# Rank counts that start at the first positions, and scatter blocks moved from a projection to the rank stage

## The chip, the cores and the metric

One core of a Trainium2 chip. The metric is the device time of one execution in microseconds (us), median of the runs shown. The engines are TensorE (PE, with its weight loads PEld), VectorE (DVE), ScalarE (ACT), GpSimd (POOL) and SyncE (SP).

## The reference

The program is a graph network over 6250 nodes (49 tiles of 128) with two attention stages over edge lists, two mixtures of experts and a weighted edge sum. What matters here is one hidden task inside it: edges arrive in an arbitrary order and have to be laid out in DRAM ordered by their node, so that a segment sum or a segment maximum becomes a walk over neighbours. In the reference these are lines such as

```python
amax = jax.ops.segment_max(alpha, node, num_segments=num_nodes)
asum = jax.ops.segment_sum(alpha, node, num_segments=num_nodes)
...
e_max = jax.ops.segment_max(e, dst, num_segments=M)
```

For each edge the kernel needs its place in the ordered list: the first position of its node, plus the number of earlier edges with the same node. This is the "rank".

## The kernel before

**Ranks by products.** Edges are held as 128 partitions by columns; eight columns (`GROUPS = 8`) are one turn. A node number is split into a tile (0 to 48) and a number inside the tile (0 to 127), and VectorE makes one-hot matrices of both (`hot_tile`, `hot_local`, `make_hot`, lines 289 and 291). There are two loops. The first loop counts: for each turn TensorE adds `hot_local` times `hot_tile` of each group into `ps_run`, one histogram [128 x 49] per group (`update`, line 389). From the histograms VectorE works out `first` (first position of each node) and `group_first` (the same for each of the eight groups), and splits it into three bf16 pieces `first_parts` (`split3`, four VectorE instructions, lines 1338 to 1341). `ps_run` is then cleared by a product with zeros (`group`, line 408), so that running counts start at zero.

**The second loop** places the edges, turn by turn. In each turn:

- VectorE makes the one-hots of the turn after next (lines 289, 291);
- TensorE turns `hot_local` over (`flip`, eight transposes, line 395), restores the running counts from their bf16 halves `run_hi` and `run_lo` and adds the new turn to them (`update`, lines 386, 387, 389);
- ScalarE copies the turned one-hots (line 460), then the high half of the counts (line 463); VectorE makes the low half (`rest`, line 355);
- TensorE looks up, for each of the eight columns, `first_parts` (three products, line 443), `run_hi`, `run_lo` (line 445) and the edges before this one in the column (line 446), all summed in `ps_place`; then it compares numbers inside the next turn (`equals`, lines 401, 403) and ScalarE masks that (line 467);
- VectorE multiplies `ps_place` by `hot_tile` and sums it into the places (`pick`, lines 360, 363). Its queue then holds the next one-hots.

This code exists twice. `NodeRank` ("the rank stage") ranks the 131072 edges of the last attention, 1024 columns in 128 turns. `EdgeStream` ("the edge stream") ranks the 106250 edges, 832 columns in 104 turns (of which the lookups are lines 1010, 1012, 1013 and the pick lines 917 and 919), and besides makes a record of each edge and has GpSimd scatter the records to `by_src` (line 787), eight scatters a turn. Its VectorE waits in each turn (line 914) until the scatters from two turns ago have landed, since they read the buffers that it is about to fill.

**The scatters to `by_dst`.** An independent job, `to_dst_order`, scatters 896 columns of records to `by_dst`, one indirect DMA per column from GpSimd's queue, in 56 blocks of 16 (`Stream.gpsimd`, line 1298). No stage before the hyperedge sum reads `by_dst`, so the blocks are laid beside other stages: blocks 0 to 2 beside the edge softmax, 3 and 4 beside `by_step`, 5 to 16 beside the projection `node0` and 17 to 55 beside the rank stage. Each stage is a block of the program: all engines, GpSimd too, have to end before the next begins, and GpSimd ends when its scatters have landed. Within a block the queues only meet at semaphores.

Of the kernel before, what the change touches and what calls it, by code (L numbers as in the profile page):

```python
# [27 lines left out]
P = 128  # L28
# [209 lines left out]
class NodeRank:  # L238
# [5 lines left out]
    def __init__(self, k, name, key, slot, start_i, end_i, some):  # L244
# [26 lines left out]
        self.group_first = k.sb("group_first", [P, GROUPS, NJ])  # L271
        self.first_parts = k.sb("first_parts", [P, GROUPS, 3, NJ], BF16)
        self.picked = k.sb("picked", [P, GROUPS, NJ])
# [20 lines left out]
    def vector(self, dve):  # L294
# [48 lines left out]
        for g in range(1, GROUPS):  # L343
            link(dve.tensor_tensor(self.group_first[:, g, :], self.group_first[:, g - 1, :], self.hist[:, g - 1, :],
                                   ALU.add))
        split3(dve, link, self.group_first[:, :, :], self.first_parts, self.hist[:, :, :])
        dve.sem_inc(self.cleared, 1)
# [33 lines left out]
    def tensor(self, pe):  # L381
        k, per = self.k, self.per

        def update(b, alone=True):
            if alone:
                pe.matmul(self.run, k.ident16[:, :], self.run_hi[b][:, :, :], start=True, stop=False)
                pe.matmul(self.run, k.ident16[:, :], self.run_lo[b][:, :, :], start=False, stop=False)
            for g in range(GROUPS):
                ins = pe.matmul(self.run[:, g, :], self.hot_local[b][:, g, :], self.hot_tile[b][:, g, :],
                                start=False, stop=alone and g == GROUPS - 1)  # L390
            return ins
# [32 lines left out]
        pe.wait_ge(self.cleared, 2)  # L424
        group(True, True).then_inc(self.offset, 1)
        pe.wait_ge(self.hot, 2 * per + 2)
# [4 lines left out]
        def body(i, last):  # L431
            for b in (0, 1):
                if not (last and b == 1):
                    pe.wait_ge(self.hot, i * 4 + (2 * per + 2 * b + 4))
                    flip(1 - b)
                pe.wait_ge(self.fine, i * 2 + (b + 1))
                update(b).then_inc(self.updated, 1)
                pe.wait_ge(self.earlier, i * 2 + (b + 1))
                pe.wait_ge(self.taken, i * 2 + (b + 1))
                for g in range(GROUPS):  # L440
                    own = self.local_hot[b][:, g, :]
                    for n in range(3):
                        pe.matmul(self.found[:, g, :], own, self.first_parts[:, g, n, :], start=n == 0, stop=False)
                    for part in (self.run_hi[b], self.run_lo[b]):
                        pe.matmul(self.found[:, g, :], own, part[:, g, :], start=False, stop=False)
                    ins = pe.matmul(self.found[:, g, :], self.before_me[b][:, g, :], self.hot_tile[b][:, g, :],
                                    start=False, stop=True)
                ins.then_inc(self.placed, 1)
                if not (last and b == 1):
                    pe.wait_ge(self.turned, i * 2 + (b + 2))  # L450
                    equals(1 - b)
# [246 lines left out]
class EdgeStream:  # L698
# [6 lines left out]
    def __init__(self, k, keys, hyper_parts, by_src, start_i, degree, tile_src, tile_dst):  # L705
# [38 lines left out]
        self.group_first = k.sb("group_first", [P, GROUPS, NJ])  # L744
        self.first_parts = k.sb("first_parts", [P, GROUPS, 3, NJ], BF16)
        self.picked = k.sb("picked", [P, GROUPS, NJ])
# [74 lines left out]
    def vector(self, dve):  # L821
# [63 lines left out]
        for g in range(1, GROUPS):  # L885
            link(dve.tensor_tensor(self.group_first[:, g, :], self.group_first[:, g - 1, :], self.hist[:, g - 1, :],
                                   ALU.add))
        split3(dve, link, self.group_first[:, :, :], self.first_parts, self.hist[:, :, :])

# [55 lines left out]
    def tensor(self, pe):  # L945
        k = self.k

        def update(b, alone=True):
            if alone:
                pe.matmul(self.run, k.ident16[:, :], self.run_hi[b][:, :, :], start=True, stop=False)  # L950
                pe.matmul(self.run, k.ident16[:, :], self.run_lo[b][:, :, :], start=False, stop=False)
            for g in range(GROUPS):
# [38 lines left out]
        pe.wait_ge(self.cleared, 2)  # L991
        group(True, True).then_inc(self.cleared, 1)
        pe.wait_ge(self.hot, TURNS + 1)
        equals(0)

        def body(i, last):
            for b in (0, 1):
# [9 lines left out]
                for g in range(GROUPS):  # L1007
                    own = self.local_hot[b][:, g, :]
                    for n in range(3):
                        pe.matmul(self.found[:, g, :], own, self.first_parts[:, g, n, :], start=n == 0, stop=False)  # L1010
                    for part in (self.run_hi[b], self.run_lo[b]):
                        pe.matmul(self.found[:, g, :], own, part[:, g, :], start=False, stop=False)
                    ins = pe.matmul(self.found[:, g, :], self.before_me[b][:, g, :], self.hot_tile[b][:, g, :],
                                    start=False, stop=True)
# [832 lines left out]
def graph_network(nc, x, src, dst, edge_weight, attr, w_gnn, att, wr, br, w1, b1, g1, be1, m1, v1, w2, b2, g2, be2,  # L1847
# [3 lines left out]
    with stack:  # L1851
# [92 lines left out]
        with k.scope():  # L1944
# [3 lines left out]
            with k.scope():  # L1948
                prob = k.sb("prob", [P, STEPS, H0])
                to_hyper = k.sb("to_hyper", [P, STEPS], I32)  # L1950
                with k.scope():
# [3 lines left out]
                    with k.scope():  # L1955
                        soft = EdgeSoftmax(k, by_src, first_src, rec, hyper_slot, prob, (local, ew), to_dst)
                        with nc.Block() as block:
# [25 lines left out]
                    project(k, "node0", k.X, NB, BT, scale, shift, w_gnn, F, table=node_h,  # L1983
                            beside=lambda pool: to_dst_order.gpsimd(pool, 5, 12))
                    slot_gat = k.sb("slot_gat", [P, GC], I32)
                    with k.scope():
                        ranks = NodeRank(k, "rank_gat", edge_index[1, :], slot_gat, start_gat, end_gat, some_gat)
                        with nc.Block() as block:
# [5 lines left out]
                            @block.gpsimd  # L1994
                            def _(pool):
                                to_dst_order.gpsimd(pool, 17, STEPS // 16 - 17)

# [727 lines left out]
```

## Time and profile before

| what | value |
|---|---|
| median of three runs | 10598.7 us (10592.91 to 10601.69) |
| the profiled execution, its own time | 10603.98 us |
| its span, first to last instruction | 10602.0 us |
| PE busy | 5325.8 us, 50% of the span |
| DVE busy | 5290.3 us, 50% |
| POOL busy | 6878.8 us, 65% |
| ACT busy | 1187.6 us, 11% |
| mean granted TensorE clock | 0.723 of full speed |

The stages run one behind the other, so the shares over the span say little. For each stage one has to ask which engine ends it. Times of the trace are from the first instruction: the edge stream's second loop runs from about 480 to 1684 us, `by_step` ends at about 2081 us, the projection `node0` and its scatters follow, and the rank stage runs from 2337 to 3442 us. In a row of the timeline, "[0.60 <-PE ps_place L446]" says that the engine had been idle for 0.60 us and what released it; "issue" is a pause of the queue itself.

### The profile page before, as it was taken

The page shows a single profiled execution, that of the slowest core. Times are in us where ns is not written, and L with a number is a line of the kernel's source. Part 1 is how long each engine was busy: PE and PEld are TensorE (multiplying, and loading weights), DVE is VectorE, ACT ScalarE, POOL GpSimd, SP SyncE. Part 2 cuts the span into 40 slices and gives each one's busy share as a digit, 9 for nine tenths or more (in the row PEclk, how much of TensorE's full clock was granted, in tenths as well). Part 3 has the DMA queues.
Part 4 walks back from the last instruction along what each step waited for, and adds up shares of the span by engine and source line. Part 5 has one row for each costly group of instructions (what it writes and reads, how often), then busy time and mean ns, then how long its engine had stood idle before and what let it go on. Part 6 is the DMA issues. An engine that isn't in the chain of part 4 may idle for free. (4 is left out here: it accounts for less than half of the span.)

```text
span 10602.0 us, 123289 instructions
## 1 busy us (share of the span) xinstructions
PE 5325.8 (50%) x34145; PEld 3998.9 (38%) x34377; DVE 5290.3 (50%) x12105; ACT 1187.6 (11%) x1986; POOL 6878.8 (65%) x6550
## 2 busy tenths in 40 slices
PE   3355551114666455545555479996255553777500
PEld 2244441113555333333333355553244443444300
DVE  4866666618444566666666623332266663222114
ACT  1011110101333000000000023331100000112100
POOL 0177772477771677767777647777477773677772
PEclk8566655555777677767777679998677775888755
DMA  2022221000000333323333310000133332222214
GB/s 108 15 50 48 50 50 44 12 17 1 1 1 4 105 89 90 89 82 91 90 91 90 72 35 1 1 1 1 42 100 101 100 100 25 64 42 45 41 17 128
DMA packets 389632, 565.06 MB, mean 53 GB/s; under 512 B 167023, under 2 KB 273742, under 8 KB 387790
## 3 DMA queue, kind: packets, MB, share of 16 engines
q0 software_dynamic: 250752, 361.10, 14.1%
q1 hardware_dynamic: 106802, 170.09, 5.2%
q10 hardware_dynamic: 31900, 32.09, 0.9%
q14 instruction: 138, 1.13, 0.0%
q8 instruction: 40, 0.66, 0.0%
HBM read 476.22 MB, written 90.87 MB: 53 GB/s over the span
## 5 line engine op out<-in xcount | busy, mean ns | idle before, releaser
L1435 PE MATMUL ps_sum<-msg,hot 128*128 128x256 f32 (+1 forms) x3456 | 1282.6, 550 | 1336.6 <-DVE acc L1409 629.2
L1435 PEld LDWEIGHTS ps_sum<-msg,hot 128*128 128x128 f32 x3456 | 978.0, 291 | 1640.9 <-DVE acc L1409 667.1
L1298 POOL DMA_INDIRECT by_dst<-rec_src,hyper_slot x896 | 982.3, 1096 | 571.4 <-issue 278.9
L1298 POOL DMA_INDIRECT by_gat<-g_fields,slot_gat x1024 | 1005.1, 982 | 484.2 <-issue 484.2
L1323 POOL DMA_INDIRECT rows<-node_h,from_src x848 | 969.8, 1144 | 505.2 <-issue 272.5
L2450 POOL DMA_INDIRECT rows<-gat_table,from_i x1024 | 1015.1, 991 | 350.9 <-issue 311.7
L1323 POOL DMA_INDIRECT rows<-hyper_out,to_hyper x880 | 997.2, 1133 | 321.5 <-issue 282.3
L787 POOL DMA_INDIRECT by_src<-rec,slot x831 | 889.5, 1070 | 479.5 <-issue 243.5
L1323 POOL DMA_INDIRECT rows<-node_h,to_dst x880 | 870.6, 989 | 397.4 <-issue 281.6
L1409 DVE TENSOR_TENSOR acc<-acc,ps_sum 128x128 f32 x3520 | 871.3, 287 | 460.6 <-PE ps_sum L1435 437.3
L1435 PE MATMUL ps_sum<-rows,hot 128*128 128x256 f32 x1760 | 634.6, 538 | 558.4 <-DMA rows<-node_h,to_dst 542.8
L1435 PEld LDWEIGHTS ps_sum<-rows,hot 128*128 128x128 f32 x1760 | 487.0, 284 | 706.0 <-issue 601.9
L1710 DVE TENSOR_TENSOR part<-ps_y,bo 128x256 f32<-128x256 f32 x392 | 166.3, 424 | 676.8 <-PE ps_y L1671 663.8
L1390 DVE TENSOR_TENSOR msg<-rows,prob 128x2048 f32<-128x2048 f32 x110 | 252.1, 2292 | 466.2 <-DMA rows<-hyper_out,to_hyper 466.2
L1390 DVE TENSOR_TENSOR msg<-rows,rec_d 128x2048 f32<-128x2048 f32 x106 | 243.0, 2292 | 445.7 <-DMA rows<-node_h,from_src 445.7
L1776 PE MATMUL ps_h<-xt,w 128*128 128x448 f32 x896 | 367.1, 569 | 174.3 <-ACT hid L1801 132.2
L1409 DVE TENSOR_TENSOR sums<-sums,ps_sum 128x128 f32 (+1 forms) x1696 | 421.4, 289 | 11.3 <-DVE sums L1409 0.8
L1686 ACT ACTIVATE hid<-ps_h,bn_params 128x448 f32<-128x448 f32 x448 | 324.5, 724 | 712.3 <-PE ps_h L1662 712.3
L1671 PE MATMUL ps_y<-wo,hid 128*128 128x256 f32 x1568 | 353.1, 383 | 49.9 <-ACT hid L1686 49.9
L1817 DVE TENSOR_TENSOR y_rows<-ps_y,bo 128x256 f32<-128x256 f32 x196 | 83.2, 425 | 574.1 <-PE ps_y L1786 574.1
L1010 PE MATMUL ps_place<-first_parts,local_hot 128*128 128x49 bf16 x2496 | 199.8, 212 | 311.4 <-DVEq L918 310.1
L1786 PE MATMUL ps_y<-wo,hid 128*128 128x256 f32 x1568 | 345.9, 381 | 20.3 <-ACT hid L1801 20.3
(526 smaller groups left out, 11263.8 us busy)
## 6 DMA issues: line engine op xcount, KB each, us to landing
row_src<-rows_src SPq DMA_DIRECT2D x104, 256.0 KB
row_dst<-rows_dst SPq DMA_DIRECT2D x104, 256.0 KB
expert_y<-y_rows ACTq DMA_DIRECT2D x28, 896.0 KB, 4.1
y<-expert_y SPq DMA_DIRECT2D x28, 896.0 KB, 12.9
by_gat<-g_fields,slot_gat POOLq DMA_INDIRECT x1024
rows<-gat_table,from_i POOLq DMA_INDIRECT x1024
by_dst<-rec_src,hyper_slot POOLq DMA_INDIRECT x896
rows<-hyper_out,to_hyper POOLq DMA_INDIRECT x880, 2.7
```

Of the source, the lines that this page charges most:

```text
L787: pool.indirect_dma_start(out=self.by_src, out_offset=bass.IndirectOffsetOnAxis(ap=self.slot[b][:, g:g + 1], axis=0), in_=self.rec[b][:, g ...
L1010: pe.matmul(self.found[:, g, :], own, self.first_parts[:, g, n, :], start=n == 0, stop=False)
L1298: pool.indirect_dma_start(out=self.out, out_offset=bass.IndirectOffsetOnAxis(ap=self.slot[:, at:at + 1], axis=0), in_=self.fields[:, at, : ...
L1323: pool.indirect_dma_start(out=self.rows[h][:, u, :], out_offset=None, in_=self.table, in_offset=bass.IndirectOffsetOnAxis(ap=self.index[:, ...
L1390: dve.tensor_tensor(msg[h][:, :, 0:F].rearrange("p u (a c) -> p u a c", a=H0), g.rows[h][:, :, :].rearrange("p u (a c) -> p u a c", a=H0), ...
L1409: dve.tensor_tensor(into, into, ps[u][:, lo:hi], ALU.add).then_inc(added, 1)
L1435: pe.matmul(ps[u][:, 0:width], hot[h][:, u, :], msg[h][:, u, 0:width], start=True, stop=True).then_inc(summed, 1)
L1671: ins = pe.matmul(ps_y[m % 4][:, 0:F], hid[-1][:, a, u * P:(u + 1) * P], wo[:, e, a, :], start=a == 0, stop=a == ct - 1)
L1686: act.activation(hid[n][:, c, half * wide:(half + 1) * wide], ps_h[g % 4][:, 0:wide], func, bias=t[:, e, c:c + 1], scale=1.0 if s is None ...
L1776: ins = pe.matmul(self.ps_h[g % 4][:, 0:wide], self.w[:, e, a, c * P:(c + 1) * P], self.norm.xt[:, a, half * wide:(half + 1) * wide], star ...
L1786: ins = pe.matmul(self.ps_y[m % 3][:, 0:F], self.hid[:, a, u * P:(u + 1) * P], self.wo[:, e, a, :], start=a == 0, stop=a == ct - 1)
L2450: pool.indirect_dma_start(out=rows[b % 2][:, c, :], out_offset=None, in_=gat_table, in_offset=bass.IndirectOffsetOnAxis(ap=from_i[:, at:at ...
```

## The change

In both rank codes the running counts no longer start at zero. `group_first` is split into two bf16 halves that are written straight into `run_hi[1]` and `run_lo[1]` (two VectorE instructions in place of four), and TensorE loads `ps_run` from them with the same two products that restore the counts in each turn (in place of the clearing product, and in the edge stream of two clearing products). The three lookups in `first_parts` are left out of each column, and the first of the remaining ones opens the sum. The other edit moves blocks of scatters: 5 blocks lie beside the projection, 46 beside the rank stage (before 12 and 39).

```diff
@@ NodeRank.vector and EdgeStream.vector
-        split3(dve, link, self.group_first[:, :, :], self.first_parts, self.hist[:, :, :])
+        link(dve.tensor_copy(self.run_hi[1][:, :, :], self.group_first[:, :, :]))
+        link(dve.tensor_tensor(self.run_lo[1][:, :, :], self.group_first[:, :, :], self.run_hi[1][:, :, :], ALU.subtract))
@@ NodeRank.tensor and EdgeStream.tensor
+        def restore(b, stop):
+            pe.matmul(self.run, k.ident16[:, :], self.run_hi[b][:, :, :], start=True, stop=False)
+            return pe.matmul(self.run, k.ident16[:, :], self.run_lo[b][:, :, :], start=False, stop=stop)
+
         def update(b, alone=True):
             if alone:
-                pe.matmul(self.run, k.ident16[:, :], self.run_hi[b][:, :, :], start=True, stop=False)
-                pe.matmul(self.run, k.ident16[:, :], self.run_lo[b][:, :, :], start=False, stop=False)
+                restore(b, False)
...
         pe.wait_ge(self.cleared, 2)
-        group(True, True).then_inc(self.offset, 1)
+        restore(1, True).then_inc(self.offset, 1)
...
                     own = self.local_hot[b][:, g, :]
-                    for n in range(3):
-                        pe.matmul(self.found[:, g, :], own, self.first_parts[:, g, n, :], start=n == 0, stop=False)
-                    for part in (self.run_hi[b], self.run_lo[b]):
-                        pe.matmul(self.found[:, g, :], own, part[:, g, :], start=False, stop=False)
+                    pe.matmul(self.found[:, g, :], own, self.run_hi[b][:, g, :], start=True, stop=False)
+                    pe.matmul(self.found[:, g, :], own, self.run_lo[b][:, g, :], start=False, stop=False)
@@ graph_network
                     project(k, "node0", k.X, NB, BT, scale, shift, w_gnn, F, table=node_h,
-                            beside=lambda pool: to_dst_order.gpsimd(pool, 5, 12))
+                            beside=lambda pool: to_dst_order.gpsimd(pool, 5, 5))
...
                             @block.gpsimd
                             def _(pool):
-                                to_dst_order.gpsimd(pool, 17, STEPS // 16 - 17)
+                                to_dst_order.gpsimd(pool, 10, STEPS // 16 - 10)
```

## Rows read from the trace of the kernel before

**Rows 1.** Busy time in three stretches: us, then busy us (x instructions) by engine.
```profile
core 0: us, PE busy (x) PEld busy (x) DVE busy (x) ACT busy (x) POOL busy (x), PEclk, DMA share, GB/s
2156.00:2329.04 173.04, 0.00 (x0) 0.00 (x0) 0.00 (x0) 0.00 (x0) 130.88 (x135) 0.50 0.03 1
2348.67:2556.00 207.33, 66.11 (x1025) 48.87 (x1025) 206.49 (x256) 0.00 (x0) 167.33 (x129) 0.50 0.02 1
2576.64:3245.83 669.19, 426.12 (x7350) 360.55 (x7448) 331.59 (x490) 243.71 (x295) 520.34 (x474) 0.79 0.03 1
```

**Rows 2.** Timeline of GpSimd, stage ends: start us, us, engine, line, operation, idle before.
```profile
2082.69 0.97 POOL L1298 DMA_INDIRECT by_dst<-rec_src,hyper_slot  x1 [4.91 <-POOLq L1245]
...
2328.07 0.97 POOL L1298 DMA_INDIRECT by_dst<-rec_src,hyper_slot  x1 [0.30 <-issue]
...
3245.04 0.97 POOL L1298 DMA_INDIRECT by_dst<-rec_src,hyper_slot  x1 [0.30 <-issue]
```

**Rows 3.** Timeline of SyncE's issues, first of rank stage and of next stage.
```profile
2337.11 0.37 SPq L282 DMA_DIRECT2D key_i<-in_L_ffn_edge_index  x1
3442.03 0.36 SPq L1839 DMA_DIRECT2D g_src<-in_L_ffn_edge_index  x1
```

**Rows 4.** Waits, rank stage's second loop: total us, times, longest.
```profile
DVE run_lo L355 <- ACT run_hi L463: 307.1, 126, 2.6
DVE picked L360 <- PE ps_place L446: 83.3, 107, 2.4
```

**Rows 5.** Timeline of all engines, one turn of the second loop.
```profile
2801.94 1.23 DVE L289 TENSOR_TENSOR hot_local<-iota,local 128x1024 bf16<-128x1024 bf16 x1
...
2803.70 1.03 PE L395 MATMUL ps_turn<-ident,hot_local 128*128 128x128 bf16 x8 [2.40 <-DVE hot_tile L291]
...
2805.55 0.30 PE L443 MATMUL ps_place<-first_parts,local_hot 128*128 128x49 bf16 x3
...
2806.28 0.57 DVE L355 TENSOR_TENSOR run_lo<-ps_run,run_hi 128x392 bf16<-128x392 f32 x1 [2.63 <-ACT run_hi L463]
...
2807.22 0.18 PE L446 MATMUL ps_place<-hot_tile,before_me 128*128 128x49 bf16 x1
...
2807.44 0.57 DVE L360 TENSOR_TENSOR picked<-ps_place,hot_tile 128x392 f32<-128x392 f32 x1 [0.60 <-PE ps_place L446]
...
2808.93 1.22 DVE L289 TENSOR_TENSOR hot_local<-iota,local 128x1024 bf16<-128x1024 bf16 x1
```

**Rows 6.** Timeline of all engines, a shorter turn of the same loop.
```profile
2815.85 1.23 DVE L289 TENSOR_TENSOR hot_local<-iota,local 128x1024 bf16<-128x1024 bf16 x1
...
2817.61 0.62 PE L395 MATMUL ps_turn<-ident,hot_local 128*128 128x128 bf16 x8 [2.40 <-DVE hot_tile L291]
...
2820.18 0.55 DVE L360 TENSOR_TENSOR picked<-ps_place,hot_tile 128x392 f32<-128x392 f32 x1
...
2821.66 1.22 DVE L289 TENSOR_TENSOR hot_local<-iota,local 128x1024 bf16<-128x1024 bf16 x1
```

**Rows 7.** Timeline of GpSimd, four lengthened scatters of the second loop.
```profile
2802.33 1.68 POOL L1298 DMA_INDIRECT by_dst<-rec_src,hyper_slot  x1 [0.30 <-issue]
...
2809.42 1.58 POOL L1298 DMA_INDIRECT by_dst<-rec_src,hyper_slot  x1 [0.30 <-issue]
...
2816.41 1.51 POOL L1298 DMA_INDIRECT by_dst<-rec_src,hyper_slot  x1 [0.30 <-issue]
...
2822.06 1.67 POOL L1298 DMA_INDIRECT by_dst<-rec_src,hyper_slot  x1 [0.30 <-issue]
```

**Rows 8.** Waits, edge stream: total us, times, longest.
```profile
DVE rec L914 <- DMA by_src<-rec,slot: 394.8, 102, 5.8
POOL by_src L787 <- issue: 243.5, 799, 0.3
```

**Rows 9.** Timeline of VectorE, edge stream's start.
```profile
460.01 0.37 DVE L1340 CAST first_parts<-hist 128x392 bf16<-128x392 f32 x1
460.42 0.57 DVE L1341 TENSOR_TENSOR first_parts<-hist,first_parts 128x392 bf16<-128x392 f32 x1
```

More of the change, by code:

```diff
@@ L271, in __init__ @@
         self.group_first = k.sb("group_first", [P, GROUPS, NJ])
-        self.first_parts = k.sb("first_parts", [P, GROUPS, 3, NJ], BF16)
         self.picked = k.sb("picked", [P, GROUPS, NJ])
@@ L744, in __init__ @@
         self.group_first = k.sb("group_first", [P, GROUPS, NJ])
-        self.first_parts = k.sb("first_parts", [P, GROUPS, 3, NJ], BF16)
         self.picked = k.sb("picked", [P, GROUPS, NJ])
@@ L887, in vector @@
                                    ALU.add))
-        split3(dve, link, self.group_first[:, :, :], self.first_parts, self.hist[:, :, :])
+        link(dve.tensor_copy(self.run_hi[1][:, :, :], self.group_first[:, :, :]))
+        link(dve.tensor_tensor(self.run_lo[1][:, :, :], self.group_first[:, :, :], self.run_hi[1][:, :, :], ALU.subtract))
         link(dve.tensor_reduce(self.total[:, 0:MJ], self.line[:, :, :].rearrange("p g j -> p j g"), AX.X, ALU.add))
@@ L946, in tensor, with restore @@
         k = self.k
+        def restore(b, stop):
+            pe.matmul(self.run, k.ident16[:, :], self.run_hi[b][:, :, :], start=True, stop=False)
+            return pe.matmul(self.run, k.ident16[:, :], self.run_lo[b][:, :, :], start=False, stop=stop)
         def update(b, alone=True):
             if alone:
-                pe.matmul(self.run, k.ident16[:, :], self.run_hi[b][:, :, :], start=True, stop=False)
-                pe.matmul(self.run, k.ident16[:, :], self.run_lo[b][:, :, :], start=False, stop=False)
+                restore(b, False)
             for g in range(GROUPS):
@@ L991, in tensor @@
         pe.wait_ge(self.cleared, 2)
-        group(True, True).then_inc(self.cleared, 1)
+        restore(1, True).then_inc(self.cleared, 1)
         pe.wait_ge(self.hot, TURNS + 1)
@@ L1008, in body @@
                     own = self.local_hot[b][:, g, :]
[L1009 to L1012, printed above, removed]
+                    pe.matmul(self.found[:, g, :], own, self.run_hi[b][:, g, :], start=True, stop=False)
+                    pe.matmul(self.found[:, g, :], own, self.run_lo[b][:, g, :], start=False, stop=False)
                     ins = pe.matmul(self.found[:, g, :], self.before_me[b][:, g, :], self.hot_tile[b][:, g, :],
```

## The prediction

> **What bounds the kernel now.** The program is a row of stages, each closed by its slowest queue, so I read the table of busy time by stretch first, then each queue's timeline where stages meet, then the waits inside the two rank loops.
>
> The first stretch of the table shows a stage that waits for GpSimd alone: from 2156 to 2329 us every engine but POOL is at zero while it issues 135 scatters [rows 1]. The projection is finished; its block stays open for the scatters of blocks 5 to 16. Their 192 scatters start at 2082.69 and the last ends at 2328.07 + 0.97 = 2329.04 [rows 2], 1.28 us each.
>
> In the rank stage it is the other way round. The stretch of 669 us holds 490 VectorE instructions, five a turn, so 98 turns of 6.83 us, and ends where POOL's scatters end [rows 1, 2]; the turns go on for 196 us more until SyncE opens the next stage at 3442.03, 1104.9 us after the first issue of the stage [rows 3]. Here the chain of turns sets the end, and POOL has 196 us to spare.
>
> One turn, one-hots to one-hots, takes 6.99 us [rows 5]: one-hots, eight transposes at 2803.70, update, lookups from 2805.55 to 2807.22, pick at 2807.44, sum, next one-hots. The last wait in it is VectorE's for the lookups, 0.60 us, after the low half of the counts (2806.28 to 2806.85) was made. Over the loop this wait adds up to 83.3 us, and the wait for ScalarE's high half to 307.1 us [rows 4].
>
> The edge stream's second loop has neither limit. POOL pauses only for its own 0.3 us issue gap (799 times), and VectorE waits 394.8 us in 102 turns for landed scatters, 3.9 us a turn [rows 8]. POOL sets its pace.
>
> **The edit of the blocks.** Seven blocks, 112 scatters, leave the projection. Without other engines at work a scatter takes 173.04/135.5 = 1.277 us [rows 1], so the block closes 112 x 1.277 = 143.0 us earlier, at about 2186. That is still 30 us after the projection's own work has ended at 2156, so nothing else takes over: **-143.0 us**. The projection's loads and stores are SyncE's and are not behind these scatters.
>
> **The three lookups less, in the rank stage.** 24 of 48 products a turn go. The 48 start over 1.67 us [rows 5], 0.036 us apart, so the last one comes some 0.85 us earlier. But VectorE's wait for them is 0.60 us in that turn, and the low half ends only at 2806.85, so the turn gets shorter by the wait and no more. The mean is 83.3 us in 126 turns, 0.66 us [rows 4]; the turn becomes 6.83 - 0.66 = 6.17 us. After that ScalarE's two copies and the low half bind.
>
> The bounds of the new turn come from two rows. The turn of rows 6 has no wait for the lookups and its transposes take 0.62 us (TensorE at 2.4 GHz): 5.81 us. The turn of rows 5 has transposes of 1.03 us (1.2 GHz); less its wait, and with the pick 0.48 us behind the low half, it gives 6.99 - 0.68 = 6.31 us. I take 6.17, the mean that the sum of waits gives with the present mixture of the two levels; the granted clock of the stretch is 0.79 [rows 1].
>
> The Trainium skill (TensorE: Matmul & The Clock Gate, What's actually happening) says that the clock is at 1.2 GHz after an idle stretch and at 2.4 GHz after a busy one. By it fewer products make the low level more frequent; that is a rival below, priced by the row.
>
> Start and end of the loop: two of four VectorE instructions of the split go, 0.37 and 0.57 us with their gaps, 1.0 us; the same two stand in the edge stream's rows [rows 9]. The first two and last two turns give about 0.6 us each where the pick waits, 1.8 us. The second restoring product of 0.3 us lies beside the one-hots. So the chain of turns would end at 1104.9 - 2.8 - 125 x 0.66 = 1019.6 us after the stage's start.
>
> **But POOL now has 736 scatters here, not 624, and it is no longer hidden.** How fast it goes beside the turns is the question. Beside the first loop it does 129 scatters in 207 us, 1.61 us each, one per VectorE turn; beside the second 474 in 669 us, 1.41 us each [rows 1]. The rows of single scatters say why. Most take 0.97 us plus the 0.30 us gap, 1.277 in all, but one a turn takes 1.5 to 1.7 us [rows 7], and it is always the one that overlaps the two one-hot instructions: the scatter begun at 2802.33 ends at 2804.01, 0.37 us after `hot_tile` ended (2803.64). So each turn holds POOL up until 0.37 us after the one-hots, and from there it runs freely to the next. In a turn of 6.99 us the next lengthened scatter is the fifth (2802.33 to 2809.42); in the turn of 5.81 us it is the fourth (2816.41 to 2822.06) [rows 6, 7]. The number is whole: five need 5 x 1.277 = 6.4 us, more than a turn of 6.17 (and in fact more than 5.81 to 6.31). **A shorter turn costs POOL a scatter a turn: four instead of five, 1.54 us each.**
>
> The sum: 624 - 474 = 150 scatters were done when the loop's turns became regular, at 2576.64, 239.5 us after the stage's start [rows 1, 3], 1.6 us earlier now. 736 - 150 = 586 are left. The 125 turns take 771 us and carry 500. The other 86 follow: one ends 2.1 us after the last one-hots began, 85 x 1.277 = 108.5 us alone. POOL ends at 237.9 + 771 + 2.1 + 108.5 = 1119.5. It has to wait until the writes have landed, and then the stage closes: from the last scatter of the projection's block to the next SyncE issue it was 2337.11 - 2329.04 = 8.1 us [rows 2, 3]; at the least nothing. I take 6, and 1.5 for a pause or two of its queue: the stage closes at 1127 against 1104.9, **+22 us**. So the shorter turns gain nothing here, but cost what POOL loses by them.
>
> The rule that speaks against this: the Trainium skill (SBUF — State Buffer, Who interferes with whom) gives VectorE and GpSimd one shared pair of ports under a lock, but infers that a `tensor_tensor`, which the one-hots are, does not hold up descriptor writing. The trace does not agree: the scatters of rows 7 are lengthened beside such instructions. By the rule POOL would keep 1.277 us, the last rival but one.
>
> **The edge stream.** The 24 products a turn go too (2496 in all), beside VectorE's wait for landed scatters; if that cover of 3.9 us a turn were gone, they would be worth up to 1 us a turn. POOL's pace stays. Only the start moves: 0.37 + 0.57 us and gaps of the split [rows 9], 1.0 us, less a little for the larger restoring product: **-1 us**.
>
> **Sum**: -143.0 + 22 - 1 = -122 us. The profiled execution's own time was 10603.98, 5.3 us above the median; against the median it is 10598.7 - 122 = 10476.7, **10477 us**.
>
> **The rivals.** With four a turn the stage's end moves by 125 us per us of turn.
> - *Low clock throughout* (the clock rule above): turns of 6.31 us, 17 us above the forecast: 10494. For it: of 76 products and transposes a turn TensorE loses 24. Against: turns that shorten bring its work closer together. 0.13.
> - *High clock throughout*: turns of 5.81, 45 us below the forecast: 10432. For it the shorter pauses between turns, against it the same 24 products. 0.06.
> - *POOL keeps its pace of 1.41 us a scatter*, the number not being whole: at the end of the turns (1019.6) it has 781/1.41 = 554 of 586, ends at about 1061 and the stage at 1067, 38 us earlier than before; with -143 and -1 that is 10417. For it speaks only the mean. 0.08.
> - *The turns do not shorten* (the change does not do what it says, since another step, ScalarE's copies say, comes last anyway): POOL stays hidden, -143 - 2: 10454. Rows 6 speak against. 0.04.
> - *POOL is not held up at all* (the port rule): 586 x 1.277 = 748, it ends at 986, the turns close the stage at 1020, 85 us earlier than before: 10370. 0.03.
> - *Slower*: in each turn a second VectorE instruction (the low half, say) holds POOL up, and it makes three scatters a turn. Then 210 are left after 375, 268 us alone: the stage closes at 1287, 182 us later than before: 10637. It turns the sign once fewer than 3.2 a turn are made. Neither turn in rows 7 shows a second lengthened one. 0.03.
>
> **Numbers.** The forecast has 0.60, with a range of its own of 10463 to 10488 (the turn +-0.08 us, the landing 0 to 8 us); 0.03 is for none of these. The range of 10425 to 10505 takes in all cases but the third, fifth and sixth. What a measurement can tell from no change is 0.2%, 21 us. Slower holds the last rival and a remainder, 0.04; same 0.02; faster 0.94.
>
> **What the new profile would show.** GpSimd's scatters beside the projection end near 2186 with the other engines idle for 30 us. Turns of some 6.1 to 6.25 us with hardly a wait of line 360 for TensorE. Four scatters between lengthened ones. At the end of the rank stage some 100 us in which only POOL works, and the next stage's first issue about 1127 us after the rank stage's. Edge stream: the same length within 2 us. The prediction is wrong if POOL makes five or three a turn, or if the turns come out outside 5.8 to 6.4 us.

## The result and the profile after

| | before | after |
|---|---|---|
| median of four runs each, us | 10600.19 (10592.91 to 10602.2) | 10422.42 (10411.51 to 10430.97) |
| the profiled execution, own time | 10603.98 | 10411.51 |
| its span | 10602.0 | 10409.7 |
| mean granted clock | 0.723 | 0.712 |

The ratio is 0.9833 (95%: 0.9819 to 0.9847): 178 us less, where 122 were forecast. The forecast of 10477 is 55 us too high, and the result lies 2.6 us below the range (10425 to 10505). The executions of after spread over 19 us, and the profiled one is the lowest of four, so the trace shows 192.5 us less where the medians show 177.8. The differences read from the trace below add up to the 192.5, not to the 177.8.

**Where the stages begin and end.** SyncE's and GpSimd's timelines of after, the rows that answer to [rows 2, 3]:

```profile
2184.63 0.37 SPq L281 DMA_DIRECT2D key_i<-in_L_ffn_edge_index  x1
...
3250.95 0.36 SPq L1841 DMA_DIRECT2D g_src<-in_L_ffn_edge_index  x1
```

```profile
2074.58 0.97 POOL L1300 DMA_INDIRECT by_dst<-rec_src,hyper_slot  x1 [4.91 <-POOLq L1247]
...
2175.51 0.97 POOL L1300 DMA_INDIRECT by_dst<-rec_src,hyper_slot  x1 [0.30 <-issue]
...
3243.14 0.97 POOL L1300 DMA_INDIRECT by_dst<-rec_src,hyper_slot  x1 [0.30 <-issue]
```

The projection's scatters run from 2074.58 to 2176.48 (the last one's 0.97 us included) and the rank stage from 2184.63 to 3250.95. With [rows 2, 3]:

| part of the span | before | after | difference | forecast |
|---|---|---|---|---|
| up to the first scatter beside the projection | 2082.7 | 2074.6 | -8.1 | -1 |
| from there to the first issue of the rank stage | 254.4 | 110.1 | -144.4 | -143.0 |
| rank stage, to the next stage's first issue | 1104.9 | 1066.3 | -38.6 | **+22** |
| the rest | 7160.0 | 7158.7 | -1.2 | 0 |

So one term failed, the rank stage, by 61 us, and it had the wrong sign. The -8.1 us of the first row are no effect of the edit that can be told from chance: e2 below has the code of before up to there and puts this scatter at 2080.49 us, and in the five kernels that share the new edge stream with its old one-hots (after, e1, e3, e4 and e5) it starts at 2074.58 to 2085.38 us.

**Inside the rank stage.** Windows of after: the idle end of the projection's block, the first loop, the second loop, and the stage's end. The columns are those of [rows 1].

```profile
2147.00:2176.48 29.48, 0.00 (x0) 0.00 (x0) 0.00 (x0) 0.00 (x0) 22.48 (x24) 0.50 0.03 1
2196.34:2403.00 206.66, 65.50 (x1020) 48.58 (x1021) 206.46 (x256) 0.00 (x0) 166.96 (x128) 0.50 0.02 1
2422.60:3186.28 763.68, 460.50 (x6376) 372.67 (x6500) 414.67 (x625) 310.25 (x376) 592.26 (x542) 0.74 0.03 1
3198.04:3244.11 46.07, 0.00 (x0) 0.00 (x0) 0.01 (x1) 0.00 (x0) 35.10 (x37) 0.50 0.03 1
```

The first row lies in the idle stretch, some 30 us in which GpSimd is alone, as forecast (the last instruction of another engine ends at 2142.24). The last row is new: 46 us in which GpSimd makes 37 scatters and no other engine does anything. The stage is now ended by GpSimd, which was also forecast, but the stage ends only 53 us after the turns and not 107 us. Its last scatter ends at 3244.11, and 6.8 us later the next stage begins (forecast 7.5). The third row shows why it is early: 542 scatters in 763.68 us beside the turns, where 500 in 771 were forecast. That is 1.409 us each, as before (669.19 / 474 = 1.412, from [rows 1]).

The waits of the same loop, as in [rows 4] (total us, times, longest):

```profile
DVE run_lo L355 <- ACT run_hi L464: 306.9, 126, 2.6
...
DVE picked L360 <- PE ps_place L447: 2.4, 1, 2.4
```

The wait for the lookups has gone from 83.3 us to 2.4, ScalarE's copy still binds, and the turns are as forecast: 763.68 / 125 = 6.11 us, forecast 6.17.

**Single turns** show what the forecast left out. VectorE's one-hots and GpSimd's scatters of three turns of after:

```profile
2605.08 1.23 DVE L288 TENSOR_TENSOR hot_local<-iota,local 128x1024 bf16<-128x1024 bf16 x1
2606.22 0.56 DVE L290 TENSOR_TENSOR hot_tile<-iota,tile 128x392 bf16<-128x392 bf16 x1
...
2611.39 1.23 DVE L288 TENSOR_TENSOR hot_local<-iota,local 128x1024 bf16<-128x1024 bf16 x1
2612.53 0.62 DVE L290 TENSOR_TENSOR hot_tile<-iota,tile 128x392 bf16<-128x392 bf16 x1
...
2617.68 1.24 DVE L288 TENSOR_TENSOR hot_local<-iota,local 128x1024 bf16<-128x1024 bf16 x1
2618.84 0.55 DVE L290 TENSOR_TENSOR hot_tile<-iota,tile 128x392 bf16<-128x392 bf16 x1
```

```profile
2605.48 1.67 POOL L1300 DMA_INDIRECT by_dst<-rec_src,hyper_slot  x1 [0.30 <-issue]
2607.45 0.97 POOL L1300 DMA_INDIRECT by_dst<-rec_src,hyper_slot  x1 [0.30 <-issue]
2608.73 0.97 POOL L1300 DMA_INDIRECT by_dst<-rec_src,hyper_slot  x1 [0.30 <-issue]
2610.01 0.97 POOL L1300 DMA_INDIRECT by_dst<-rec_src,hyper_slot  x1 [0.30 <-issue]
2611.28 0.97 POOL L1300 DMA_INDIRECT by_dst<-rec_src,hyper_slot  x1 [0.30 <-issue]
2612.56 0.97 POOL L1300 DMA_INDIRECT by_dst<-rec_src,hyper_slot  x1 [0.30 <-issue]
...
2617.66 0.97 POOL L1300 DMA_INDIRECT by_dst<-rec_src,hyper_slot  x1 [0.30 <-issue]
2618.94 1.30 POOL L1300 DMA_INDIRECT by_dst<-rec_src,hyper_slot  x1 [0.30 <-issue]
```

The scatter begun at 2605.48 starts 0.40 us after the one-hots (2605.08) and takes 1.67 us, as in [rows 7]. From there the starts follow 1.27 to 1.28 us apart, and after three more the next is at 2611.28, which is 0.11 us *ahead* of the next one-hots (2611.39). This one takes 0.97 us, although all but its first 0.11 us lie beside them. The next, at 2612.56, takes 0.97 us too. The turn had no lengthened scatter. The one at 2617.66 in the turn after isn't lengthened either; its successor, at 2618.94, is, by 0.33 us.

Sorted by where the scatter starts, counted from the start of `hot_local`, 125 turns of after's second loop give (123 of them have a start in the first two rows):

| start after `hot_local`, us | number | duration, us | its end |
|---|---|---|---|
| -0.11 to +0.03 | 44 | 0.97 | unchanged |
| 0.12 to 0.87 | 79 | 1.95 down to 1.20 | 2.07 us after `hot_local` began, 0.37 after `hot_tile` ended |
| 1.16 to 1.31, behind one of the first row | 45 | 14 times 0.97, 31 times 1.30 to 1.38 | lengthened: 0.85 after `hot_tile` ended |

In the trace of before it is 2 turns of the first kind in 99 counted (starts at -0.13 and -0.03), in e2 below 2 in 122. Not each turn holds GpSimd up, then, but each turn in which it happens to start a scatter *inside* the one-hots.

Counted by the single instruction and not by the pair, one rule covers all three rows. A scatter that starts up to 0.03 us into `hot_local` or `hot_tile` takes 0.97 us. One that starts later in it ends 0.845 us after the end of that same instruction: `hot_local` lasts 1.225 us, and 1.225 + 0.845 = 2.07, the end in the second row (that it is also 0.37 us after the end of the pair is only because `hot_tile` ends 0.48 us after `hot_local`). In the third row the 14 short ones start 0.021 to 0.030 us into `hot_tile`, the 31 long ones 0.031 to 0.097 us. And the waiting goes both ways: beside the 14 short ones `hot_tile` takes 0.62 to 0.63 us and beside the 31 long ones 0.55 to 0.56, as the lines of 2612.53 (0.62, with the scatter of 2612.56) and 2618.84 (0.55, with that of 2618.94) show. Whichever of the two comes first is not held up, and the other waits for it.

### The profile page after: what moved, and what is told of

The parts are those of the page before. It is cut to its first block and busy times, and to the rows that moved or that the text cites. A ratio compares the mean times of both kernels' runs of the same rounds, so it can differ in the third digit from the quotient of the medians.

```text
span 10409.7 us, 112151 instructions
## 1 busy us (share of the span) xinstructions
PE 5182.8 (50%) x28578; PEld 3838.1 (37%) x28810; DVE 5278.4 (51%) x12101; ACT 1186.3 (11%) x1986; POOL 6880.5 (66%) x6550
## 5 line engine op out<-in xcount | busy, mean ns | idle before, releaser
L1778 PE MATMUL ps_h<-xt,w 128*128 128x448 f32 x896 | 364.9, 566 | 172.8 <-ACT hid L1803 129.6
L1664 PE MATMUL ps_h<-xt,w 128*128 128x448 f32 x896 | 346.6, 540 | 7.3 <-ACT xt L1520 7.3
```

The source lines that it names most:

```text
L1664: ins = pe.matmul(ps_h[g % 4][:, 0:wide], w[:, e, a, c * P:(c + 1) * P], src[:, a, half * wide:(half + 1) * wide], start=a == 0, stop=a == ...
L1778: ins = pe.matmul(self.ps_h[g % 4][:, 0:wide], self.w[:, e, a, c * P:(c + 1) * P], self.norm.xt[:, a, half * wide:(half + 1) * wide], star ...
```

## The experiments

Values are medians of four runs each with their extremes, and the ratio to the kernel before run beside them (10605.51 us beside the first four, 10606.4 beside the last three). Behind the rank stage, where no edit acts, the nine traces differ by up to 15 us (7155.6 to 7170.2 us), so a difference of a few us between whole times says nothing; the rank stage's own length is the firmer number. The table collects what the traces show of it. The diffs below are against after, that of e2 against before. Offsets are from the stage's first SyncE issue.

| kernel | scatters in it | mean turn | turns end | GpSimd ends | stage |
|---|---|---|---|---|---|
| before | 624 | 6.82 | 1104.4 | 908.9 | 1104.9 |
| after | 736 | 6.11 | 1013.4 | 1059.5 | 1066.3 |
| e1_lookups_only | 624 | 6.08 | 1009.7 | 907.3 | 1010.2 |
| e2_blocks_only | 736 | 6.81 | 1103.1 | 1068.7 | 1103.6 |
| e3_seven_blocks | 704 | 6.10 | 1011.7 | 1018.1 | 1022.3 |
| e4_one_product_back | 736 | 6.33 | 1040.1 | 1033.3 | 1040.6 |
| e5_numbers_in_psum | 736 | 6.07 | 1005.7 | 950.0 | 1006.2 |
| e6_psum_both | 736 | 6.07 | 1006.7 | 948.9 | 1007.2 |
| e7_psum_three_blocks | 768 | 6.09 | 1009.4 | 990.9 | 1009.9 |

### e1: the counts and lookups alone

The blocks stay at 12 and 39.

```diff
-                            beside=lambda pool: to_dst_order.gpsimd(pool, 5, 5))
+                            beside=lambda pool: to_dst_order.gpsimd(pool, 5, 12))
...
-                                to_dst_order.gpsimd(pool, 10, STEPS // 16 - 10)
+                                to_dst_order.gpsimd(pool, 17, STEPS // 16 - 17)
```

> The changed rank codes, with the blocks as before (12 beside the projection, 39 beside the rank stage). Both theories: turns of 6.13 us as in the changed kernel, the chain of turns ends the rank stage (about 1018 us after its start against 1104.9 before, -87), GpSimd is done before it, edge stream -1 to -5 us; total about -90 us, 10510. The whole-number theory (each turn holds GpSimd up, four scatters a turn) has four scatters a turn in all turns of 5.8 to 6.3 us, so 624 scatters end at about 150 + 474/4 turns, 965 us after the stage's start. The slip theory (a scatter that starts just ahead of the one-hots, or up to 0.03 us into them, passes unlengthened) has 4.3 a turn, and they end at about 905 us.

Measured: 10519.42 us (10517.81 to 10520.97), ratio 0.9918 (0.9902 to 0.9935). Windows of its rank stage, split where GpSimd's last scatter ends:

```profile
2337.20:3244.51 907.31, 495.74 (x6822) 379.82 (x6822) 592.03 (x850) 275.32 (x335) 711.16 (x624) 0.69 0.03 2
3244.51:3347.42 102.91, 62.09 (x867) 47.88 (x866) 56.24 (x85) 40.35 (x49) 0.00 (x1) 0.78 0.00 0
```

The 624 scatters are done 907.3 us after the stage's start, as in before (908.9), though each turn is 0.74 us shorter. The whole-number rule asked for about 965. After that the turns run for another 103 us alone. Alone, the lookups take 94.7 us out of the stage (the medians of the whole kernel differ by 86.1).

### e2: the blocks alone

The kernel before, with 5 and 46 blocks.

```diff
-                            beside=lambda pool: to_dst_order.gpsimd(pool, 5, 12))
+                            beside=lambda pool: to_dst_order.gpsimd(pool, 5, 5))
...
-                                to_dst_order.gpsimd(pool, 17, STEPS // 16 - 17)
+                                to_dst_order.gpsimd(pool, 10, STEPS // 16 - 10)
```

> The kernel before with 5 blocks beside the projection and 46 beside the rank stage, lookups as before. The projection's block closes 143 to 145 us earlier. Turns stay at 6.83 us and end the stage 1104.9 us after its start; GpSimd, at 1.41 us a scatter, ends at about 1066 and stays hidden. Total -144 us, 10456. So together with the lookups-only kernel (-90) the sum would be -234, and the changed kernel's -178 to -190 is short of it by what GpSimd's queue takes over. If GpSimd went slower than 1.41 with more to do, it would end the stage here too and this kernel would be slower than 10456.

Measured: 10465.56 us (10458.32 to 10473.17), ratio 0.987 (0.9853 to 0.9886). Its SyncE and its last scatter:

```profile
2190.55 0.37 SPq L282 DMA_DIRECT2D key_i<-in_L_ffn_edge_index  x1
...
3294.16 0.36 SPq L1839 DMA_DIRECT2D g_src<-in_L_ffn_edge_index  x1
```

```profile
3258.24 0.97 POOL L1298 DMA_INDIRECT by_dst<-rec_src,hyper_slot  x1 [0.31 <-issue]
```

All 736 scatters fit beside turns of 6.81 us: the last one ends at 3259.21, 35 us before the stage does. The stage has its length of before (1103.6), and begins 146.6 us earlier. One edit gives 140 us, the other 86, and both together 178 of these 226: the rest goes into the 53 us in which after's rank stage waits for GpSimd.

### e3: seven blocks beside the projection

```diff
-                            beside=lambda pool: to_dst_order.gpsimd(pool, 5, 5))
+                            beside=lambda pool: to_dst_order.gpsimd(pool, 5, 7))
...
-                                to_dst_order.gpsimd(pool, 10, STEPS // 16 - 10)
+                                to_dst_order.gpsimd(pool, 12, STEPS // 16 - 12)
```

> The changed kernel with 7 blocks beside the projection and 44 beside the rank stage. If GpSimd's queue ends both blocks, as the trace of the changed kernel says, two blocks moved back cost the projection 32 x 1.277 = 41 us and give the rank stage's tail, in which GpSimd is alone, 41 us back (it had 47 us alone): within 5 us of the changed kernel. If something else ended the rank stage, it would be about 41 us slower.

Measured: 10426.91 us (10423.03 to 10433.64), ratio 0.9832 (0.9816 to 0.9848), the same as after.

```profile
2230.90 0.37 SPq L281 DMA_DIRECT2D key_i<-in_L_ffn_edge_index  x1
...
3253.25 0.36 SPq L1841 DMA_DIRECT2D g_src<-in_L_ffn_edge_index  x1
```

```profile
3248.07 0.97 POOL L1300 DMA_INDIRECT by_dst<-rec_src,hyper_slot  x1 [0.30 <-issue]
```

32 scatters were moved back. Against after, the rank stage starts 46.3 us later, and is 44.0 us shorter (1022.3). GpSimd ends both blocks, so a scatter costs its 1.28 us in the one or in the other. By this the number of blocks is not what limits after; the pace of GpSimd is.

### e4: one of the three products put back in the rank stage

```diff
                     pe.matmul(self.found[:, g, :], own, self.run_hi[b][:, g, :], start=True, stop=False)
+                    pe.matmul(self.found[:, g, :], own, self.blank16[:, g, :], start=False, stop=False)
                     pe.matmul(self.found[:, g, :], own, self.run_lo[b][:, g, :], start=False, stop=False)
```

> The changed kernel with one of the three lookups put back in the rank stage (a product with zeros, eight a turn, result unchanged). At the 1.2 GHz level the turn grows from 6.31 to about 6.64 us, at 2.4 GHz it stays at 5.81; mean 6.4. Whole-number and slip theories both have five scatters in a turn of 6.64 and four in one of 5.81, mean about 1.36 us a scatter; the stage closes about 1050 to 1060 us after its start, some 10 us earlier than in the changed kernel (1066), though its turns are longer: 10412 against 10422. If GpSimd's pace were a fixed 1.41 us a scatter whatever the turn, it would close at 1067, the same time as the changed kernel. If the turns ended the stage, it would be 30 us slower than the changed kernel.

Measured: 10402.7 us (10391.02 to 10406.22), ratio 0.9805 (0.9789 to 0.9822). More work, and 20 us *less* time than after. The slowest execution of e4 (10406.22) is below the fastest of after (10411.51), though the intervals of the two ratios just touch; the rank stage alone is 25.7 us shorter. Its second loop and its stage's next issue:

```profile
2431.48:3222.00 790.52, 509.74 (x7500) 406.07 (x7500) 422.32 (x625) 308.67 (x376) 608.01 (x583) 0.76 0.03 1
```

```profile
2193.48 0.37 SPq L281 DMA_DIRECT2D key_i<-in_L_ffn_edge_index  x1
...
3234.08 0.36 SPq L1842 DMA_DIRECT2D g_src<-in_L_ffn_edge_index  x1
```

583 scatters in 790.52 us are 1.356 us each, 4.66 a turn, where after has 1.409 and 4.34. A turn is 0.21 us longer, and the turns end 27 us later, but GpSimd ends 26 us earlier and no longer ends the stage. Only 12 of its 126 turns have a scatter that starts between -0.14 and +0.01 us and goes through. So more turns hold one, and yet the pace is better, because the held ones start late: 64 of them start 0.78 to 0.97 us into the one-hots and take 1.29 to 1.09 us, only 33 start at 0.11 to 0.6. In after 71 of the 79 start at 0.12 to 0.6 us and take 1.95 to 1.55. The cause is the turn's length again: turns of e4 with the transposes at TensorE's lower level (1.04 us) last up to 6.64 us, and a held scatter's fifth start, 7.48 us after its one-hots, then falls at 7.48 - 6.64 = 0.84 us into the next ones. The mean duration is 608.01 / 583 = 1.043 us, in after 592.26 / 542 = 1.093, and 0.97 for a free one.

### e5: the number row of the rank stage's one-hots in PSUM

The one-hots compare a row of numbers (`iota16`) with the node numbers. Here the row is copied once to PSUM, as float32, and both one-hots read it there. They have then one input from SBUF in place of two.

```diff
+        self.ps_iota = k.ps("ps_iota", [P, 512])
...
-        dve.tensor_tensor(self.hot_local[b][:, :, :], self.iota16[:, :].unsqueeze(1).to_broadcast([P, GROUPS, P]),
+        dve.tensor_tensor(self.hot_local[b][:, :, :], self.ps_iota[:, 0:P].unsqueeze(1).to_broadcast([P, GROUPS, P]),
...
-        dve.tensor_tensor(self.hot_tile[b][:, :, :], self.iota16[:, 0:NJ].unsqueeze(1).to_broadcast([P, GROUPS, NJ]),
+        dve.tensor_tensor(self.hot_tile[b][:, :, :], self.ps_iota[:, 0:NJ].unsqueeze(1).to_broadcast([P, GROUPS, NJ]),
...
+        link(dve.tensor_copy(self.ps_iota[:, 0:P], k.iota[:, :]))
```

> The changed kernel, but in the rank stage the two one-hot instructions read the row of numbers 0 to 127 from PSUM (f32) in place of SBUF (bf16), so each has one SBUF input instead of two. Theory: it is these two instructions that hold GpSimd up, through their second SBUF input (the Trainium skill, SBUF - State Buffer, Who interferes with whom, has two-input instructions contend with GpSimd's reads). Then all scatters beside both loops take 0.97 us plus the gap, 1.277 each, 736 of them end 941 us after the stage's start, and the turns end it at about 1014: -52 against the changed kernel, 10370. Rival 1: the hold-up comes from any busy VectorE or has nothing to do with the operands: the stage stays at 1066. Rival 2: reading PSUM makes the one-hots longer, 0.1 us each or more: 256 turns of both loops grow by 25 us or more and eat half of the gain.

Measured: 10374.82 us (10371.45 to 10377.48), ratio 0.9786 (0.977 to 0.9802). Its windows (first and second loop), one turn on VectorE, and the same time on GpSimd:

```profile
2207.17:2413.00 205.83, 65.71 (x1025) 48.85 (x1025) 205.42 (x256) 0.00 (x0) 155.78 (x161) 0.50 0.03 1
2432.09:3145.45 713.36, 449.43 (x6093) 347.48 (x6094) 388.21 (x587) 289.34 (x352) 538.30 (x554) 0.75 0.03 1
```

```profile
2704.60 1.23 DVE L289 TENSOR_TENSOR hot_local<-ps_iota,local 128x1024 bf16<-128x1024 f32 x1
2705.74 0.56 DVE L291 TENSOR_TENSOR hot_tile<-ps_iota,tile 128x392 bf16<-128x392 f32 x1
```

```profile
2705.26 0.97 POOL L1302 DMA_INDIRECT by_dst<-rec_src,hyper_slot  x1 [0.30 <-issue]
2706.54 0.97 POOL L1302 DMA_INDIRECT by_dst<-rec_src,hyper_slot  x1 [0.31 <-issue]
```

The scatter begun at 2705.26 starts 0.66 us after `hot_local` (2704.60), where one of after takes 1.42 us. It takes 0.97 us. So do all 93 that start 0.1 to 1.1 us into the one-hots of this loop, and all the others within 0.01 us: 538.30 / 554 = 0.972 us beside the second loop, 155.78 / 161 = 0.968 beside the first, where after has 166.96 / 128 = 1.304. The one-hots themselves take no longer (1.23 and 0.56 us). GpSimd is done 950.0 us after the stage's start instead of 1059.5, the turns end the stage, and it is 60.1 us shorter than in after. (It begins 10.9 us later, behind an edge stream of 1209.3 us; the medians of the whole kernel differ by 48 us.) VectorE is as busy as in after, so its being at work is not what holds a scatter up.

The edit changed two things, the row's place (PSUM for SBUF) and its type (float32 for bf16). A later stage of the same execution tells them apart. Its one-hots have both inputs in SBUF and in float32, beside GpSimd's indirect gathers:

```profile
3786.70 1.23 DVE L1382 TENSOR_TENSOR hot<-iota,local_d 128x1024 f32<-128x1024 f32 x1 [0.21 <-issue]
```

```profile
3787.29 1.46 POOL L1327 DMA_INDIRECT rows<-node_h,from_src  x1 [0.30 <-issue]
```

The gather starts 0.59 us into the one-hots and ends 0.82 us after them. All 288 that start 0.05 to 1.0 us into such an instruction are lengthened, to 1.04 to 1.95 us, and end 0.81 to 0.86 us after it; the 303 that start 0.1 to 1.0 us ahead of one take 0.94 to 0.96 us. So float32 does not free GpSimd. What holds a scatter up beside these one-hots is their second input in SBUF.

### e6: the same in the edge stream too

As e5, and in the edge stream's one-hots also (`iota16` replaced by a row in PSUM in all four `tensor_tensor` that read it, three through `same` and `hot_want`; the row is allocated and copied as in e5):

```diff
-                out[b][:, :, :], self.iota16[:, 0:width].unsqueeze(1).to_broadcast([P, GROUPS, width]),
+                out[b][:, :, :], self.ps_iota[:, 0:width].unsqueeze(1).to_broadcast([P, GROUPS, width]),
...
-        dve.tensor_tensor(self.hot_want[b][:, :, :], self.iota16[:, 0:MJ].unsqueeze(1).to_broadcast([P, GROUPS, MJ]),
+        dve.tensor_tensor(self.hot_want[b][:, :, :], self.ps_iota[:, 0:MJ].unsqueeze(1).to_broadcast([P, GROUPS, MJ]),
```

> The same in the edge stream too. There GpSimd sets the pace, 1204 us for 880 scatters, 1.37 each, and two scatters a turn are lengthened, by 0.3 us each: one beside the one-hots, one beside the two tensor_scalar instructions that compare rows. If the one-hots' second SBUF input is the cause of the first, the stream gets 0.3 us a turn shorter, 30 us in 104 turns, and at most 80 us if the second goes too (880 x 1.277 = 1124). Total 10290 to 10340. If not, the stream stays at 1201 to 1207 us.

Measured: 10287.19 us (10277.56 to 10291.35), ratio 0.9701 (0.9685 to 0.9717). The edge stream from its first to its last scatter, in after and then in e6:

```profile
475.38:1676.37 1200.99, 550.27 (x7038) 454.27 (x7140) 725.41 (x1847) 153.37 (x203) 932.44 (x880) 0.56 0.20 48
```

```profile
476.60:1613.40 1136.80, 564.80 (x7140) 436.62 (x7140) 732.40 (x1847) 152.88 (x203) 867.94 (x880) 0.60 0.23 51
```

880 scatters take 932.44 us in after, 1.060 each, and 867.94 here, 0.986. The stretch is 64.2 us shorter, and those are the 64.5 us less of scatter time: this loop runs at GpSimd's pace, as [rows 8] say. VectorE's wait for landed scatters is not gone there (312.4 us in 85 times, in after 394.7 in 101), so GpSimd still sets the pace. The edge stream of after is the shortest of the seven with the old one-hots in it (1201.0; the others take 1203.5 to 1209.3). Against e5 the rank stage begins 73.7 us earlier, and the median is 87.6 us lower, 3 us below the range that was expected.

The scatters are not all free here. The edge stream has a second kind of instruction that holds them, `tensor_scalar` with a single tensor in SBUF. In after:

```profile
1002.05 0.48 DVE L818 TENSOR_SCALAR hyper_hot<-row_dst,part_f 128x1024 bf16<-128x1024 bf16 x1
```

```profile
1002.11 1.27 POOL L787 DMA_INDIRECT by_src<-rec,slot  x1 [0.30 <-issue]
```

97 scatters of after start 0.05 to 0.15 us into `hyper_hot` and end 0.84 to 0.86 us after it; another 95 are held by `hot_local`. In e6 68 of 831 are still lengthened, 51 of them by `hyper_hot` and its neighbour `local_hot`; of the other 17, 15 by 0.1 us or less, no cause was read. A second input in SBUF is thus one thing that holds GpSimd up in this kernel, and not the only one.

### e7: e6 with three blocks beside the projection

```diff
-                            beside=lambda pool: to_dst_order.gpsimd(pool, 5, 5))
+                            beside=lambda pool: to_dst_order.gpsimd(pool, 5, 3))
...
-                                to_dst_order.gpsimd(pool, 10, STEPS // 16 - 10)
+                                to_dst_order.gpsimd(pool, 8, STEPS // 16 - 8)
```

> The kernel with the numbers in PSUM in both, with 3 blocks beside the projection and 48 beside the rank stage. If GpSimd is not held up, 768 scatters end at 768 x 1.277 = 981 us in the rank stage, still before the turns at 1014, and the projection's block closes with its own work, about 25 to 28 us earlier: that much faster than with five blocks. If GpSimd is held up as in the changed kernel, the 32 scatters come back at the end of the rank stage and nothing is won.

Measured: 10254.94 us (10243.34 to 10258.17), ratio 0.9669 (0.9653 to 0.9685), the fastest of all: 168 us below after. Its issues, last scatters of both blocks, and the projection's last copies on ScalarE:

```profile
2077.67 0.37 SPq L282 DMA_DIRECT2D key_i<-in_L_ffn_edge_index  x1
...
3087.57 0.36 SPq L1845 DMA_DIRECT2D g_src<-in_L_ffn_edge_index  x1
```

```profile
2067.47 0.97 POOL L1304 DMA_INDIRECT by_dst<-rec_src,hyper_slot  x1 [0.30 <-issue]
...
3067.57 0.97 POOL L1304 DMA_INDIRECT by_dst<-rec_src,hyper_slot  x1 [0.30 <-issue]
```

```profile
2072.62 0.37 ACT L1605 COPY rows<-ps_w 128x256 f32<-128x256 f32 x1 [0.22 <-PE ps_w L1586]
```

The projection's block now ends with its own work (ScalarE's last copy ends at 2072.99; the last scatter there at 2068.44), and the rank stage with its turns (768 scatters end 19 us before it does). GpSimd ends neither of the two. Against e6 the median is 32 us lower, and the rank stage begins 44 us earlier in the trace, where 25 to 28 us were expected.

## Why the prediction was wrong

Its steps, in its own order:

- **The blocks beside the projection: right.** -144.4 us for -143.0, with the idle 30 us where they were said to be.
- **The turn: right.** 6.11 us for 6.17, the wait for the lookups 2.4 us for 83.3, and the turns end at 1013.4 for 1019.6. In e1 the turn alone takes 94.7 us out of the stage.
- **"So each turn holds POOL up until 0.37 us after the one-hots ... The number is whole ... four scatters a turn instead of five": wrong, and this is the step that failed.** The 0.37 us are right for each scatter that is held by `hot_local` (79 in after). That *each* turn holds one is not. A turn of 6.31 us, the upper bound that the prediction gave itself, is just long enough: after a held scatter the starts lie at 2.37, 3.64, 4.92 and 6.20 us, and 6.20 is 0.11 us ahead of the next one-hots, where a scatter goes through unlengthened. The turn of 5.81 us has its start at 6.20 - 5.81 = 0.39, and [rows 5]' turn of 6.99 us has a fifth at 7.48 - 6.99 = 0.49, both held. All 44 scatters that pass stand behind turns of 6.23 to 6.37 us, none behind a shorter one. The prediction looked at turns of 5.81 and 6.99 us, found a held scatter in both, and took the rule for all lengths between. With 44 such turns in 125, GpSimd makes 542 scatters and not 500, and stays at 1.41 us each. e1 shows the same by itself (its 624 scatters end at 907 and not at 965), and e4 shows that the pace does not simply fall or rise with the turn's length (1.412 us a scatter at turns of 6.82 us, 1.409 at 6.11, 1.356 at 6.33).
- **Rival three** (GpSimd keeps its pace of 1.41 us) had 0.08 and gave 10417, an end of the scatters at 1061 and of the stage at 1067. Measured: 10422.42, 1059.5 and 1066.3. Its reason, "the number not being whole", is borne out, 4.33 a turn. That it is the *same* pace as before is a coincidence of this turn's length, since e4 and e5 have others.
- **The last term, the landing: right**, 6.8 us for 7.5.
- **The edge stream, -1: not told apart.** From its first to its last scatter it takes 1204.9 us in before and 1201.0 in after, but 1206.5 in e1 and 1206.9 in e2, with the new lookups and the old. Of the difference only 1 us has a cause that the rows show, the two split instructions less.
- **The rival from the port rule** (GpSimd not held up at all) was rejected rightly for this kernel; its 986 for the end of GpSimd was not seen in after. e5 makes what it described: every scatter free, GpSimd done at 950. The Trainium skill (SBUF — State Buffer, Who interferes with whom) says that a VectorE instruction with two SBUF inputs contends with a GpSimd instruction that reads SBUF, and that one with at most one such input, outside the two-port modes, does not. The runs agree with both halves: 1.304 us a scatter beside the first loop with two inputs, 0.968 with one. The Trainium skill (SBUF — State Buffer, Who interferes with whom) also infers that `tensor_tensor` does not hold up descriptor writing, and the prediction told only this half. The inference does not hold for these indirect scatters, which are lengthened to as much as 1.95 us. Whether that is because an indirect scatter also reads its row numbers (`hyper_slot`) from SBUF, no run here shows.
- **The clock rivals**: the granted clock of the second loop fell from 0.79 [rows 1] to 0.74, towards the lower level as the first clock rival said, but the mean turn still came out 0.06 us below the forecast.

**What would have saved it.** The prediction had a held scatter's end, the scatter's 1.277 us and the bounds of the turn. Stepping the starts on through turns of 5.8, 6.1 and 6.3 us, instead of dividing, shows that at 6.2 to 6.3 us a start falls just ahead of the one-hots. The range was cut at 10425, above the case of 0.08 (10417), and so missed by 2.6 us what that case gave.

**Open.** The traces show that whichever of the scatter and the VectorE instruction comes first makes the other wait, with the border at a start some 0.03 us into the instruction (over all nine traces the latest that passes starts 0.042 us into it, the earliest that is held 0.031); which part of the scatter's 0.97 us needs what they share is not shown. The pace was not measured at a fixed turn length over a range of lengths; that it turns on the phase rests on the sorted starts, e1 and e4. No run took the hold of the edge stream's `tensor_scalar` away.

## What to carry to other kernels

A queue that is held up at one place of another engine's loop has no mean cost: step its instructions through the loop at each length that the loop takes, and look for starts that just miss the place. Moving work under a loop is worth what the loop's end is *not* moved by: look who ends the stage afterwards, and if two stages are both ended by the same queue, moving work between them gives nothing (e3), and what helps is to speed that queue up (e5 to e7). Before GpSimd's scatters are shared out, take away what lengthens them: here one constant operand moved to PSUM in both rank codes was worth 168 us together with the blocks that it made room for.

## What the hardware showed that was not expected

- A scatter of 128 rows takes 0.97 us on GpSimd's queue plus a pause of 0.30, and up to 1.95 beside two `tensor_tensor` that read both inputs from SBUF (1024 and 392 elements a partition, bf16). With one input in PSUM it takes 0.97 throughout, and the two instructions last as long as before (1.23 and 0.56 us). Float32 inputs that are both in SBUF hold GpSimd just as bf16 ones do (288 of 288 gathers in e5), and so do the edge stream's bf16 `tensor_scalar` of 1024 elements (97 scatters in after).
- Whether it is lengthened hangs on its start against the single VectorE instruction: up to 0.03 us into it not, later in it always, until 0.845 us after the end of that instruction (0.82 for the gathers), which lengthens nothing in the instruction's last 0.12 us. When the scatter comes first, the VectorE instruction is the one that waits (`hot_tile` 0.62 us for 0.56).
- More work on TensorE made the kernel faster (e4, 10402.7 against 10422.42 us), since the turn's length changed the phase in which GpSimd meets it.
